# Node work between the gather stages of a graph network, in a new order

### What is the reference?

```
x = layernorm(x + first_network(x, src, dst, ...))
edge_attr = mlp(ln(edge_embed))
for l in range(L):                                   # L = 3
    h = ln(x) * n1g + n1b
    q, kn, vn = h[dst] @ Wq + bq, h[src] @ Wkn + bkn, h[src] @ Wvn + bvn
    alpha = softmax over the edges of a node of (q * (kn + ke)).sum(-1) / scale
    agg = segment_sum((vn + ve) * alpha, dst)        # ke, ve from edge_attr
    gate = sigmoid(agg @ Wih + bih + h @ Whh + bhh)
    x = x + (agg + gate * (h @ Wself + bself - agg)) @ Wout + bout
    x = x + mlp(ln(x) * n2g + n2b)
return layernorm(x + ln(x_after_the_layers))
```

### What does the change do?

- First boundary: `x` after the first network is used where TensorE and ScalarE left it (`xT0`), not stored to `x1Td` and loaded again into `nX`. Transposes, normalization, queries and tables go by halves, between the blocks of the node state. `x1Nd` is stored after the tables.
- Each step of the node update has its own semaphore in place of one for each engine and half, so that blocks can be issued in another order: in the first half mixed block by block with the fetched sums, in the second half with the tables of the next layer. ScalarE gets small `load_table` activations ahead of changes of function.
- The first two loads of source indices are issued ahead of the store of `nH`. The four weights of the edges have a semaphore of their own (`l_e`).
- In the layer loop the wait of GpSimd on `kv_ready` in the middle of each chunk goes.
- The staging of the tables (`nkv`) moves to `S1`; the order of the buffers in memory changes.

The core of the diff, in the order SyncE, GpSimd, TensorE, ScalarE, VectorE:

```diff
-NTW, NLW = 19, 28
+NTW, NEW, NLW = 15, 4, 28
...
+UBANK = (3, 4, 5, 3, 4, 5, 6)
...
-            sp.wait_ge(u_act, 1 + 2 * NB)
-            sp.dma_start(x1Td[:, :], xT0[:, :]).then_inc(u_out, 16)
-            sp.dma_start(x1Nd[:, :], xn0p).then_inc(u_out, 16)
-            sp.wait_ge(u_out, 32)
-            sp.wait_ge(zq, 16 * NCH)
-            sp.wait_ge(ea_out, 16 * (NCH + 1))
-            sp.dma_start(nX, x1Td[:, :]).then_inc(a_x, 16)
-            sp.wait_ge(a_x, 16)
...
+            def store_nodes(m, x=nX):
-                hold(sp, waits_sp, n_dve, m * NB + NB)
-                sp.dma_start(hTd[:, :], nH).then_inc(h_out, 16)
...
+                for u in range(2):
+                    sources(u, u)
+                hold(sp, waits_sp, n_dve, l * NB + NB)
+                sp.dma_start(hTd[:, :], nH).then_inc(h_out, 16)
                 hold(sp, waits_sp, h_out, (l + 1) * 32)
...
                 for u in range(2):
-                    sources(u, u)
                     features(u, u)
...
+            store_table(0, range(NB))
+            store_nodes(0, xT0)
+            sp.dma_start(x1Nd[:, :], xn0p).then_inc(u_out, 16)
+            sp.wait_ge(u_out, 16)
+            sp.wait_ge(ea_out, 16 * (NCH + 1))
...
                         gathers(u, G1, tabkv, lambda t: got1[u][t // 8], range(C // 2))
-                        hold(pool, waits_pool, kv_ready, (l * NCH + c) * PT + 1)
                         gathers(u, G1, tabkv, lambda t: got1[u][t // 8], range(C // 2, C))
...
+            def turn_nodes(half, banks):
+
+                for k in half:
+                    c0, w = BLK[k]
+                    pe.wait_ge(u_norm, k + 1)
+                    for j in range(w // P):
+                        m = c0 // P + j
+                        last = tr(PS[:, banks[k], j * P:(j + 1) * P], xn0p[:, m * P:(m + 1) * P], ident[:, :])
+                    last.then_inc(u_turn, 1)
...
+            def first_half(l, prep):
+
+                own(l)
+                turned(l, 0)
+                gates(l, 0)
+                turned(l, 1)
+                gates(l, 1)
+                hold(pe, waits_pe, prep_dve, prep)
+                output(l, 0)
+                turned(l, 2)
+                gates(l, 2)
+                output(l, 1)
+                output(l, 2)
+                variances(l, HALVES[0])
+                hidden(l, 0, 0)
+                hidden(l, 0, 1)
+                folded(l, 0)
...
+            turn_nodes(HALVES[0], UBANK)
+            spreads(0, HALVES[0], sq0)
+            tiles(0, range(0, 11), xT0)
+            pe.wait_ge(u_copy, len(HALVES[0]))
+            turn_nodes(HALVES[1], UBANK)
+            tiles(0, range(11, 12), xT0)
+            pe.wait_ge(u_copy, HALVES[1].start + 1)
+            tiles(0, range(12, 15), xT0)
+            spreads(0, HALVES[1], sq0)
+            pe.wait_ge(u_copy, NB)
+            tiles(0, range(15, NTILE), xT0)
+            mean_squares(0, sq0)
...
-                own(l)
-                turned(l, 0)
-                gates(l, 0)
-                hold(pe, waits_pe, prep_dve, 2 * l + 4)
-                network(l, 0)
-                turned(l, 1)
-                updated(l, 0)
-                tiles(l + 1, 0, range(0, 3))
-                spreads(l + 1, 0)
-                gates(l, 1)
-                tiles(l + 1, 0, range(3, len(TILES[0])))
-                network(l, 1)
-                updated(l, 1)
-                tiles(l + 1, 1, range(0, 3))
-                spreads(l + 1, 1)
-                tiles(l + 1, 1, range(3, len(TILES[1])))
+                first_half(l, 2 * l + 4)
+                turned(l, 3)
+                turned(l, 4)
+                tiles(l + 1, range(0, 3), ready=l)
+                spreads(l + 1, HALVES[0])
+                turned(l, 5)
+                turned(l, 6)
+                for k in HALVES[1]:
+                    gates(l, k)
+                tiles(l + 1, range(3, 4))
+                for k in HALVES[1]:
+                    output(l, k)
+                tiles(l + 1, range(4, 6), ready=l)
+                variances(l, HALVES[1])
+                tiles(l + 1, range(6, 11), ready=l)
+                hidden(l, 1, 0)
+                tiles(l + 1, range(11, 12))
+                hidden(l, 1, 1)
+                folded(l, 1)
+                tiles(l + 1, range(12, 15), ready=l)
+                spreads(l + 1, HALVES[1])
+                tiles(l + 1, range(15, NTILE), ready=l)
...
+            def turned_nodes(h):
+
+                at = slice(8 * HALVES[h].start, min(8 * HALVES[h].stop, NT))
+                act.wait_ge(u_var, h + 1)
+                f(n49[0][:, at], n49[7][:, at], ACT.Sqrt, bias=epsc[:, 0:1], scale=1.0 / D).then_inc(u_sqrt, 1)
                 for k in HALVES[h]:
                     c0, w = BLK[k]
...
+            node_gates(HALVES[0])
+            turned_nodes(0)
+            act.wait_ge(u_copy, len(HALVES[0]))
+            for k in HALVES[0]:
+                square_of_x(0, k, None, xT0, sq0)
+            node_root(0, HALVES[0])
+            node_gates(HALVES[1])
+            turned_nodes(1)
+            act.wait_ge(u_copy, NB)
+            for k in HALVES[1]:
+                square_of_x(0, k, None, xT0, sq0)
+            for k in HALVES[1]:
+                node_root(0, [k])
+            act.wait_ge(ea_out, 16 * (NCH + 1))
...
+            def node_norm(h):
+
+                at = slice(8 * HALVES[h].start, min(8 * HALVES[h].stop, NT))
+                dve.wait_ge(u_sqrt, h + 1)
+                v.reciprocal(n49[1][:, at], n49[0][:, at])
+                settle()
+                for k in HALVES[h]:
+                    at = slice(8 * k, min(8 * k + 8, NT))
+                    tt(xn0[:, at, :], xn0[:, at, :], along(n49[1][:, at], [P, at.stop - at.start, D]), ALU.mult).then_inc(u_norm, 1)
...
+            def first_half(l):
+
+                sums(l, 0)
+                mix(l, 0)
+                sums(l, 1)
+                add_output(l, 0)
+                mix(l, 1)
+                sums(l, 2)
+                add_output(l, 1)
+                mix(l, 2)
+                add_output(l, 2)
+                for k in HALVES[0]:
+                    normed(l, k)
+                sums(l, 3)
+                sums(l, 4)
+                for k in HALVES[0]:
+                    add_folded(l, k)
+                sums(l, 5)
+                sums(l, 6)
...
+            node_state(0)
+            node_state(1)
+            node_state(2).then_inc(u_var, 1)
+            node_norm(0)
+            node_state(3)
+            dve.wait_ge(u_turn, 1)
+            table_start(0)
+            node_state(4)
+            dve.wait_ge(prep_pe, 1)
+            table_folds()
+            settle().then_inc(prep_dve, 1)
+            node_roots(0, HALVES[0])
+            tables(0, 0)
+            node_state(5)
+            tables(0, 1)
+            node_state(6).then_inc(u_var, 1)
+            node_norm(1)
+            tables(0, 2)
+            for k in HALVES[1]:
+                node_roots(0, [k])
+                tables(0, k)
...
-                sums(l, 0)
-                mix(l, 0)
-                onto_x(l, 0, 3, BOUT)
-                normed(l, 0)
-                sums(l, 1)
-                onto_x(l, 0, 7, MB2)
+                first_half(l)
+                node_roots(l + 1, HALVES[0])
                 tables(l + 1, 0)
-                mix(l, 1)
-                onto_x(l, 1, 3, BOUT)
-                normed(l, 1)
-                onto_x(l, 1, 7, MB2)
+                for k in HALVES[1]:
+                    mix(l, k)
+                for k in HALVES[1]:
+                    add_output(l, k)
                 tables(l + 1, 1)
+                for k in HALVES[1]:
+                    normed(l, k)
+                tables(l + 1, 2)
+                for k in HALVES[1]:
+                    add_folded(l, k)
+                for k in HALVES[1]:
+                    node_roots(l + 1, [k])
+                    tables(l + 1, k)
...
```

More of the change, by code:

```diff
@@ L170, in build @@
         d0_ready, e0_ready = sem("d0_ready"), sem("e0_ready")
-        ln_b, ln_h = [sem(f"ln_b{h}") for h in range(2)], sem("ln_h")
+        ln_b, ln_h = sem("ln_b"), sem("ln_h")
         cen_ready, sq_ready = sem("cen_ready"), sem("sq_ready")
@@ L309, in build @@
         n49 = [S0f[:, 2 * (NPR + NT) * D + NT * k:2 * (NPR + NT) * D + NT * (k + 1)] for k in range(8)]
-        xT0 = G0f[:, NT * R0:NT * R0 + NW]
+        xT0, sq0 = (G0f[:, NT * R0 + k * NW:NT * R0 + (k + 1) * NW] for k in range(2))
         first.close()
@@ L347, in build @@
         HIDDEN = (nH, nB2, nB3, nB4)
-        nkv = [Q1f[:, 4608 + 1024 * k:4608 + 1024 * (k + 1)] for k in range(2)]
+        nkv = [S1[:, :, :].rearrange("p c r -> p (c r)")[:, 1024 * k:1024 * (k + 1)] for k in range(2)]
         def kv_of(b):
@@ L799, in mean_squares, with spreads @@
-            def mean_squares(m):
-                hold(pe, waits_pe, t_dve[1], (m + 1) * len(TILES[1]))
```

(192 more changed lines are left out.)

470 lines of the change are left out of this document (201 added, 269 removed).

### What did one profiled run look like?

The page is one execution under the profiler, slowest core; times in us unless marked ns, Lnnn a source line. Parts: engine busy times, 40 slices in busy tenths (PEclk is TensorE's granted clock), DMA queues, the critical chain, the costliest instruction groups (busy, mean ns, idle before and its releaser), DMA issues.

```text
span 8921.2 us, 45077 instructions
## 1 busy us (share of the span) xinstructions
PE 3070.1 (34%) x9968; PEld 1777.7 (20%) x9968; DVE 5804.4 (65%) x6301; ACT 2848.4 (32%) x2188; POOL 6390.8 (72%) x6734
## 2 busy tenths in 40 slices
PE   2555555554322222222242222222233222322224
PEld 1111111111212112121122221112212222222122
DVE  1767767665467776667547667776654777667774
ACT  1666666665122222222222222222222222222223
POOL 6777777775577777777557777777756777777773
PEclk9877777777566656565576666566666656666556
DMA  3555555554334343334234334343323444333331
GB/s 54 204 184 179 186 184 190 188 186 139 127 133 140 134 148 136 133 133 141 90 119 147 133 133 138 136 147 137 133 71 132 141 138 147 133 133 137 137 130 62
DMA packets 402933, 1248.27 MB, mean 140 GB/s; under 512 B 193413, under 2 KB 251222, under 8 KB 357318
## 3 DMA queue, kind: packets, MB, share of 16 engines
q0 software_dynamic: 215104, 429.19, 16.4%
q1 hardware_dynamic: 167046, 469.35, 14.8%
q10 hardware_dynamic: 20736, 349.23, 9.9%
HBM read 807.82 MB, written 439.48 MB: 140 GB/s over the span
## 4 chain that ended last, share of the span: by engine, by line
POOL 68%; issue 23%; DVE 3%; PE 2%; DMA 1%; DVEq 1%; ACT 1%; POOLq 0%; SPq 0%; ACTq 0%
POOL G L592 65%; POOL QQ L631 1%; POOL s2exp L611 1%; POOL S L598 1%; POOL G L631 1%; DVE QQ L1620 0%; PE PS L870 0%; PE PS L796 0%; PE PS L877 0%; DVEq L1773 0%; PE PS L788 0%; PE PS L804 0%; DMA st<-S 0%; DVE SX L1765 0%; DMA hTd<-G 0%
## 5 line engine op out<-in xcount | busy, mean ns | idle before, releaser
L592 POOL DMA_INDIRECT G<-tabkv,srcI x4704 | 4448.6, 946 | 1444.0 <-issue 1433.6
L817 PE MATMUL PS<-Wkvp,EA 128*128 128x256 f32 x4704 | 1620.9, 517 | 4268.9 <-DVE PX L1749 4187.9
L817 PEld LDWEIGHTS PS<-Wkvp,EA 128*128 128x128 f32 x4704 | 1216.5, 266 | 4672.7 <-DVE PX L1749 4354.1
L592 POOL DMA_INDIRECT G<-tab,srcI x1568 | 1484.7, 947 | 507.4 <-issue 501.0
L1145 ACT ACTIVATE QQ<-QQ 128x3584 f32<-128x3584 f32 x84 | 538.6, 6412 | 3151.7 <-DVE PX L1749 3041.6
L1746 DVE TENSOR_TENSOR PS<-PS,G 128x512 f32<-128x512 f32 x588 | 408.5, 695 | 1569.5 <-DMA G<-tabkv,srcI 1566.2
L1159 ACT ACTIVATE S<-SX 128x4480 f32<-128x4480 f32 x81 | 663.7, 8194 | 1237.1 <-DVEq L1773 1237.1
L1772 DVE TENSOR_TENSOR_SCAN SX<-PS,SX 128x456 f32<-128x456 f32 x756 | 763.2, 1082 | 12.2
L1735 DVE TENSOR_TENSOR_SCAN QQ<-PS,QQ 128x456 f32<-128x456 f32 x672 | 679.4, 1082 | 116.0 <-ACT QQ L1145 101.7
L1749 DVE TENSOR_TENSOR PX<-PS,QQ 128x512 f32<-128x512 f32 x588 | 624.4, 1062 | 43.9
L741 PE MATMUL PS<-hid,W2raw 128*64 128x512 f32 x1568 | 479.8, 713 | 345.0 <-ACT hid L1002 336.1
(11 more groups left out here) (348 smaller groups left out, 4049.1 us busy)
## 6 DMA issues: line engine op xcount, KB each, us to landing
st<-S ACTq DMA_DIRECT2D x81, 2240.0 KB, 7.8
EA<-eaT SPq DMA_DIRECT2D x84, 1792.0 KB, 7.8
QQ<-qexp SPq DMA_DIRECT2D x84, 1792.0 KB, 7.2
st<-S ACTq DMA_DIRECT2D x27, 3668.0 KB
G<-tabkv,srcI POOLq DMA_INDIRECT x4704, 2.5
xe<-in_edge_attr SPq DMA_DIRECT2D x28, 1792.0 KB
qexp<-zeros SPq DMA_DIRECT2D x28, 1792.0 KB, 11.0
eaT<-eaC ACTq DMA_DIRECT2D x28, 1792.0 KB
```

The source lines that it names most:

```text
L592: nc.gpsimd.indirect_dma_start(out=G[:, u, t, :], out_offset=None, in_=tab[:, :], in_offset=IND(ap=srcI[:, u, t:t + 1], axis=0)).then_inc( ...
L817: last = mm(PS[:, b + j // 2, 2 * P * (j % 2):2 * P * (j % 2) + 2 * P], EA[:, u, 4 * s + j, :], Wkvp[:, :], start=True, stop=True)
```

### How long did it take before?

| what | us |
|---|---|
| median of 3 runs | 8924.21 |
| the profiled execution: its time / its span | 8923.04 / 8921.2 |
| first boundary, 2209 to 2393: VectorE / GpSimd / TensorE busy | 82.86 / 97.45 / 61.92 |
| second boundary, 4353 to 4580: the same | 105.55 / 100.67 / 104.55 |
| third boundary, 6540 to 6767: the same | 105.70 / 101.31 / 104.88 |
| end, 8727 to 8921: the same | 91.97 / 52.30 / 85.02 |

### What was expected?

The prediction took GpSimd's 6272 gathers to bound the kernel between boundaries, so the gain came from the boundaries: 38 (first) + 24 (two layer boundaries) + 6 (end) = 68 us, 8924 to 8856 us, range 8815 to 8905 us.

### Did it help?

Faster: a run takes 0.61% less time than it did.

The changed kernel takes 8869.62 us (median of 8 runs, 8863.88 to 8871.98) against 8924.14 us for the kernel before, run beside it (8 runs, 8919.85 to 8925.75). The ratio is 0.9939, 95% interval 0.9928 to 0.995: 54.5 us faster. The profiled execution took 8867.59 us, with a span of 8865.7 us.

What follows compares the result with a forecast made beforehand.

Steps and rivals of the forecast that it cites:

- GpSimd's gathers bound the kernel and don't change: Whole kernel: 6272 gathers of about 0.946 us, each with 0.30 us of issue, set the time; the change leaves their number.
- The wait amid a chunk is worth nothing: Layer loop: GpSimd's wait for TensorE in mid-chunk is already met, so removing it gains nothing.
- The feared opposite: Layer gathers: the wait may keep breaks away, so removal costs 69 us, kernel about 8959 us; slower by over 0.2%: 0.08.
- The first boundary gains 38 us: First boundary: 38 us from dropping the trip through memory and making first-half tables while rows still arrive.
- the trip of `x` through memory: First boundary: the store and load, 8.7 and 6.7 us, go.
- the tables made early: First boundary: first-half tables made while rows still arrive, in VectorE's gaps, give the rest of the 38 us.
- the two floors: First boundary: scattering 49 queries takes 63 us, not ready before about 2338; the hidden state's store comes last, about 2355.
- The two layer boundaries gain 12 us each: Layer boundaries: about 12 us off each, 24 us for two, from a 227 us span half spent waiting in turn.
- The end gains 6 us: End of the kernel: about 6 us gained by the same reordering as at the layer boundaries.
- work by blocks and in interleaved order should take about 12 us off each: Layer boundaries: reordering removes waiting in turn, TensorE and VectorE each being busy 105 of 227 us.
- The index loads leave the path: Layer boundaries: index loads no longer delay the gathers, 1.7 us and an issue.

### Why was the prediction right, and where it was off?

It forecast 8856 us; 8869.6 us were measured, inside its range, and in the direction it gave. The boundaries gained 55 us of the 68 forecast; the terms of the two layer boundaries and of the end were mis-sized.

**GpSimd's gathers bound the kernel and don't change: right.** A layer's gathers take 1959.63 us before and 1959.75 us after.

**The wait amid a chunk is worth nothing: right.** With the wait put back alone the kernel took 0.9939 of the time before, as the changed one did, and a layer's gathers 1956.13 us against 1956.07 us in a variant without it on the same chip. The feared opposite, that this wait keeps breaks away from the gathers (0.320 us a gather in stage 0 against 0.305 us in the layers), fell in the two traces already: the idle time before the 4704 gathers is 1447.3 us without the wait and 1444.0 us with it, not 69 us more.

**The first boundary gains 38 us: right in size, and it is the main cause of the measured 54.5 us.** From the first fetch of rows to the first layer gather it took 179.86 us before and 142.26 us after, 37.6 us less. Both named parts are real. With the trip of `x` through memory put back alone, in halves, the stretch took 161.04 us, so leaving the trip out is worth 18.8 us. With VectorE computing all node states before the first table, and no trip, it took 156.47 us, so making tables while rows still arrive is worth 14.2 us. The remaining 4.6 us may be had by either, which no run shows. What both act on is the moment at which GpSimd begins to scatter 49 query columns, which takes it 62 to 65 us: 115.7 us after the first row fetch before, 73.2 us now.

The forecast put the first layer gather at about 2355, and it is at 2355.39. That this agrees to the microsecond is luck. The 2355 came from no sum, and the split behind it was off: the trip was priced at the 15.3 us that the chain of waits showed for it and is worth 18.8 us, which leaves 23 us of the 38 for the tables made early, worth 14.2 us. Of the two floors, the scatter was put at 2338 at the earliest, as if it began with the last rows at 2276; it began at 2286.28, as the first tables weren't ready sooner, and ended at 2352.7. The store of the hidden state landed at 2354.1, so it was the last, as forecast, but by less than 2 us. With the store of `x1Nd` (the node features for the final sum) moved ahead of it alone, GpSimd's wait for the hidden state went and some 2.4 us were gained, and then the scatter was the last to end.

**The two layer boundaries gain 12 us each: mis-sized, 8.1 and 5.9 us. The end gains 6 us: 3.5 us.** Each of these is read from one trace, and traces of the same code differ by up to 3 us there. The step that failed is "work by blocks and in interleaved order should take about 12 us off each". The interleaved order of the second half did what was hoped. From the first product of the hidden layer in the first half to the mean squares, the second boundary took 93.35 us before (4457.45 to 4550.80) and 81.5 us after (4424.10 to 4505.59). The windows of that stretch before and after the change (length, then PE, PEld, DVE, ACT and POOL busy with instructions, granted clock, DMA share, GB/s):

```profile
4458.00:4551.00 93.00, 70.16 (x258) 33.02 (x255) 47.91 (x142) 37.93 (x63) 39.11 (x40) 0.88 0.15 45
4424.00:4506.00 82.00, 68.69 (x258) 32.54 (x259) 48.83 (x146) 39.24 (x70) 38.07 (x39) 0.91 0.18 52
```

TensorE does the same 258 products with 13 us of idle time in place of 23. But the block-wise order of the first half lost part of it again. From the first fetch of rows to the first hidden product it took 54.3, 54.5 and 54.1 us before and 58.6, 58.1 and 67.4 us after: 4.2, 3.6 and 13.3 us lost. With the first half issued step by step again, and nothing else changed, these were 54.1, 53.5 and 56.1 us, and the kernel took 0.9912 of the time before, 8836.07 us where the kernel before takes 8915.33 us. From the first row fetch on, its layer boundaries were 11.5 and 13.4 us shorter than before the change and its end 14.7 us: near the 12 us forecast for a layer boundary. So the change holds a loss of some 20 us (4.4 + 4.6 + 11.4) inside a gain of 75.

My reasoning had counted busy time (VectorE and TensorE each 105 of 227 us) and taken the rest for waiting that a finer order removes. It didn't ask how long one block alone needs: from the transposes of the third block to the hidden layer it takes 19.3 us when only that block is left, and 19.9 us when gates, mixes and outputs of all three are left. Starting with the first block's rows instead of the third's gains about 20 us (16 rows of 1.25 us), but the first two blocks then take 21.3 us on the chain, and the chain starts late: TensorE's products on the hidden state, which stand ahead of the first transposes, held these back by 4.8 us at the second boundary and by another 8.7 us at the end, where they stand behind a product that needs `x1Nd`. With the third block's rows as the start, as by steps, neither delay is on the chain. How much of the loss would go if these products came earlier and the order stayed is open.

**The index loads leave the path: right.** The chain of waits has no such entry at the layer boundaries any more. From the landing of the hidden state to the first gather at the second boundary it is 1.3 us (4533.19 to 4534.47) in place of 3.1 us (4577.01 to 4580.10).

### What carries over to other kernels?

Before splitting a stage into pieces, find the latency of one piece alone in the trace. If the steps left for one block take about as long as those for three abreast (here 19 and 20 us), issuing block by block in the same engine queues can lose, even where the inputs arrive block by block, and a late start of its first block is paid in full; fill the gaps with other work instead, as the second half does with the next layer's tables. Where a boundary ends in a serial run on the engine that bounds the kernel (here 62 to 65 us of scatters), the thing to move is its start, and a store on another queue is worth only the difference between the two chains.

### What did the runs show of the hardware that was not expected?

- The same layer gathers took 946 ns on one chip and 944 ns on two others. All 6272 gathers together were busy 5933.5 us on the first and 5919.6 to 5925.0 us on the others, a larger difference than several of the effects studied here. A stretch between two events of the boundary was the better measure, though it differs by 2 to 3 us itself.
- The same products of TensorE cost more time where blocks go one by one. From the first row fetch at the second boundary to the hidden layer it was busy 29.74 us block by block (4365 to 4424) and 24.89 us by steps (4359 to 4414), at a granted clock of 0.69 in both; the stretch behind it in the changed kernel (4424 to 4506), where TensorE was busy 68.69 of 82 us, had 0.91. These are mixtures of its two levels, 1.2 and 2.4 GHz. The two matmuls of a gate product on 512 columns took 2.05 us where the clock read 0.50 (4406 to 4411), after TensorE had waited, and 1.02 us where it read 0.95 (4446 to 4450), after it had worked without a break. Block by block all three blocks of the first half have their first gate product at 2.05 us at this boundary; by steps, where six such products follow one another, the first three took 1.92, 1.91 and 1.78 us and the last three 1.02 us each.
- A load of a function table on ScalarE took 1.28 us each time, and one lies on the chain between the two functions of `inverse` (logarithm and exponential) at each layer boundary and at the end. The Trainium skill (ScalarE activation tables: per-element evaluation and per-set limits, "What a function is on this engine") gives 1283 ns for it, and the trace agrees.
